# Routing of the swiglu experts inside the stage of the shared experts, in a four-layer ViT tower

**Trace summary.** The page is one execution under the profiler, slowest core; times in us unless marked ns, Lnnn a source line. Parts: engine busy times, 40 slices in busy tenths (PEclk is TensorE's granted clock), DMA queues, the critical chain, the costliest instruction groups (busy, mean ns, idle before and its releaser), DMA issues. The chain is left out here.

```text
span 2740.7 us, 47816 instructions
## 1 busy us (share of the span) xinstructions
PE 2259.8 (82%) x18051; PEld 1993.1 (73%) x18051; DVE 1461.4 (53%) x3510; ACT 889.0 (32%) x1919; POOL 899.7 (33%) x816
## 2 busy tenths in 40 slices
PE   8999986699699659978888869998999977553792
PEld 7888874577588649966666669998999966442692
DVE  1577767466577644228888752222432237846313
ACT  0333337433244223335545411111111113754112
POOL 0323226500200433247675415000111136544424
PEclk9999986699899679988999959999999989555796
DMA  9500000240000435520000051003666631001452
GB/s 263 180 1 1 1 1 19 78 145 2 1 2 2 157 119 174 174 88 14 12 10 6 1 207 46 1 1 130 210 214 211 210 116 36 1 1 44 143 175 88
DMA packets 125725, 225.21 MB, mean 82 GB/s; under 512 B 15862, under 2 KB 96306, under 8 KB 118458
## 3 DMA queue, kind: packets, MB, share of 16 engines
q1 hardware_dynamic: 114938, 203.87, 22.7%
q0 software_dynamic: 10560, 18.29, 2.4%
HBM read 169.06 MB, written 53.02 MB: 81 GB/s over the span
## 5 line engine op out<-in xcount | busy, mean ns | idle before, releaser
L2588 POOL COPY bl_swiglu_w<-ahead_w2swiglu_w 128x1152 f32 x53 | 60.8, 1150 | 468.8 <-PE psum L2632 275.5
L2614 PE MATMUL psum<-bl_swiglu_xt,bl_swiglu_w 128*128 128x128 f32 x1272 | 152.8, 277 | 1.7 <-DVE bl_swiglu_hid L2695 1.1
L2658 ACT ACTIVATE bl_swiglu_sg<-psum 128x384 f32<-128x384 f32 x106 | 52.0, 491 | 310.5 <-PE psum L2621 310.5
L2614 PEld LDWEIGHTS psum<-bl_swiglu_xt,bl_swiglu_w 128*128 128x128 f32 x1272 | 150.9, 194 | 2.3 <-issue 2.3
L2685 DVE COPY bl_swiglu_xt<-psum 128x256 f32<-128x256 f32 x53 | 22.5, 425 | 206.5 <-PE psum L2599 206.5
L2670 ACT ACTIVATE bl_gelu_hid<-psum,bl_gelu_w 128x128 f32<-128x128 f32 x270 | 74.8, 376 | 124.4 <-PE psum L2621 118.6
L2632 PE MATMUL psum<-bl_swiglu_w,bl_swiglu_hid 128*128 128x192 f32 x636 | 112.1, 326 | 0.0
L2778 PE MATMUL psum<-tower_xT,ahead_shared_w 128*128 128x216 f32 x528 | 103.0, 353 | 9.9 <-SPq L123 9.9
L2588 POOL COPY bl_gelu_w<-ahead_w2gelu_w 128x1350 f32 x45 | 61.3, 1364 | 151.0 <-DVE bl_gelu_y L2705 138.0
L2823 DVE TENSOR_TENSOR shared_hid<-shared_sg,psum 128x432 f32<-128x432 f32 x66 | 39.9, 604 | 125.0 <-ACT shared_sg L2814 119.5
L2778 PEld LDWEIGHTS psum<-tower_xT,ahead_shared_w 128*128 128x128 f32 x528 | 98.5, 195 | 10.7 <-SPq L123 10.0
(11 more groups left out here) (682 smaller groups left out, 6121.8 us busy)
## 6 DMA issues: line engine op xcount, KB each, us to landing
bl_swiglu_w<-in_swiglu_w SPq DMA_DIRECT2D x53, 1152.0 KB, 5.2
rows_in<-tower_zeros SPq DMA_DIRECT2D x2, 14592.0 KB, 47.9
bl_gelu_w<-in_gelu_w SPq DMA_DIRECT2D x45, 576.0 KB, 3.8
bl_relu_w<-in_relu_w SPq DMA_DIRECT2D x26, 576.0 KB, 3.8
ahead_w2swiglu_w<-in_swiglu_w SPq DMA_DIRECT2D x1, 9216.0 KB
tok_x<-in_x SPq DMA_DIRECT2D x11, 648.0 KB, 12.2
ahead_w2gelu_w<-in_gelu_w SPq DMA_DIRECT2D x1, 5400.0 KB
bl_swiglu_xr<-rows_in SPq DMA_DIRECT2D x53, 96.0 KB, 2.0
```

Of the source, the lines that this page charges most:

```text
L2588: pool.tensor_copy(w2[:, n % DEEP], w2all[:, e, :].rearrange("p e n -> p (e n)")).then_inc(s_w2, 1)
L2614: pe.matmul(up_tile(n, j, i, side), w[:, o:o + 128], xt[:, n % 2, side, :], start=(i == 0), stop=False, skip_group_check=True)
L2658: act.activation(sg[:, j], bank_pair(n, j)[:, 0, 0:3 * BLOCK].rearrange("p (i n) -> p i n", i=3), ACT.Silu).then_inc(s_silu, 1)
```

**Timings so far.**

| what | value |
|---|---|
| median of 3 runs | 2749.65 us (2745.58 to 2753.35) |
| the profiled execution | 2742.55 us |
| its span in the profile | 2740.7 us |
| mean granted clock of TensorE | 0.869 |
| routing stage, first transpose to next stage's first matmul | 1585.50 to 1633.98 us |
| shared experts, first matmul to last addition | 1633.98 to 1876.5 us |
| first weights of the routed experts asked for | 1877.90 us |

**Computes.**

```python
logits = x @ gate_w.T                      # (tokens, 16)
scores = softmax(logits)
w, idx = top_k(scores, 2)
w = w / (w.sum(-1, keepdims=True) + 1e-8)
shared = mean over 2 of (silu(x @ wg) * (x @ wu)) @ wd
routed = sum over the 2 chosen of w * ((silu(x @ wg[e]) * (x @ wu[e])) @ wd[e])
out = shared + routed
```

**Modification.** The separate routing stage of the swiglu layer is gone. `stage_shared` begins with the transposes of all 11 pairs, copied into `xT` by ScalarE (even pairs) and VectorE (odd pairs), and TensorE waits for all of them ahead of its first expert matmul. The gate's matmuls of pair n stand in `fall(n)`, ahead of its own matmuls, and write to columns 192 and up of the same PSUM bank, which the expert leaves free. The ranks of pair n - 2 follow them. VectorE does the choice for one pair at a time behind the adding of step n; the count, the block bases, the slots and the gates are done in steps 13, 15, 16, 17 and 18. GpSimd scatters each pair when its spots are known. The shared experts' weights have become the stage's own buffers, loaded at its start ahead of the clears and of `load_ahead`. The second half of the gate gets zeros in its first 64 rows, so that both halves are multiplied with 128 rows. `make_route` itself is as before and still serves the other two layers. The diff, cut to its core (new helpers `pick`, `place_rows`, `counted`, `blocks_owned`, `slots_found` and `gates_found` hold the old stage's vector instructions, for one pair at a time):

```diff
-def weights_shared(S, A):
...
     with Stage(nc, "shared", cst) as S:
-        w1, w2 = cst["ahead"]["shared"]
+        w1 = [S.sb(f"w1{x}", [128, 3 * HID]) for x in range(N)]
+        w2 = [S.sb(f"w2{x}", [128, KC, D]) for x in range(N)]
...
-        s_w, s_up, s_silu, s_hid, s_dn, s_acc = S.sems("w", "up", "silu", "hid", "dn", "acc")
+        s_w1, s_w2 = S.sems("w10", "w11"), S.sems("w20", "w21")
+        s_up, s_silu, s_hid, s_dn, s_acc, p_T, c_TA, c_TD, s_line, c_lo, c_m, c_slot, c_all, c_nb, c_d, c_e = S.sems(
+            *"up silu hid dn acc p_T c_TA c_TD line c_lo c_m c_slot c_all c_nb c_d c_e".split())
+        ASK, RANK = 192, 192
+        COUNT, BASES, GATES = NP + 2, NP + 4, NP + 6
...
+        def lifted(p):
+            return S.psum[:, p % 6, 0:2 * C].rearrange("p (k n) -> p k n", k=2)
...
             def _(sp):
-                S.arrived(sp, s_w)
+                for x in range(N):
+                    sp.dma_start(w1[x][:], A["shared_w1"][x]).then_inc(s_w1[x], 16)
+                    sp.dma_start(w2[x][:].rearrange("p k n -> p (k n)"), A["shared_w2"][x]).then_inc(s_w2[x], 16)
+                S.load_ahead(sp)
                 S.clear_before(sp)
...
             def _(pool):
-                send_rows(pool, cst, h, 2, range(NT))
+                for p in range(NP):
+                    pool.wait_ge(c_slot, p + 1)
+                    send_rows(pool, cst, h, TOP, range(2 * p, 2 * p + 2))
...
+                def turn(p):
+                    if p >= 6:
+                        pe.wait_ge((c_TA, c_TD)[p % 2], (p - 6) // 2 + 1)
+                    for k in range(2):
+                        for u in range(G):
+                            o = k * C + u * T
+                            ins = pe.transpose(S.psum[:, p % 6, o:o + T], h[:, 2 * p + u, 64 * k:64 * k + 128], ident[0:T, 0:T])
+                    ins.then_inc(p_T, 1)
...
+                def logits(p, n):
+                    for u in range(G):
+                        cols = slice(p * C + u * T, p * C + u * T + T)
+                        for k in range(2):
+                            pe.matmul(spare(n, 0, T, ASK + u * E, ASK + u * E + E), xT[:, k, cols], wg[:, k, :],
+                                      start=(k == 0), stop=(k == 1), skip_group_check=True)
+                def ranks(p, n):
+                    pe.wait_ge(c_m, p + 1)
+                    got = spare(n, 1, T, RANK, RANK + 2 * E)
+                    pe.matmul(got, before[:], both[:, 2 * p:2 * p + 2], start=True, stop=False, skip_group_check=True)
+                    pe.matmul(got, ones[:], base[:, 2 * p:2 * p + 2], start=False, stop=True, skip_group_check=True)
...
                 def fall(n):
                     x, b = n // NP, n % 2
-                    pe.wait_ge(s_hid, n * 3 + 3)
+                    if n % NP == 0:
+                        pe.wait_ge(s_w2[x], 16)
                     if n >= 2:
                         pe.wait_ge(s_acc, n - 1)
+                    if n < NP:
+                        logits(n, n)
+                    if 2 <= n < NP + 2:
+                        ranks(n - 2, n)
...
+                    pe.wait_ge(s_hid, n * 3 + 3)
...
+                for p in range(NP):
+                    turn(p)
+                pe.wait_ge(c_TA, (NP + 1) // 2)
+                pe.wait_ge(c_TD, NP // 2)
                 rise(0)
...
+                for p in range(0, NP, 2):
+                    act.wait_ge(p_T, p + 1)
+                    act.copy(stored(p), lifted(p)).then_inc(c_TA, 1)
                 for n in range(N * NP):
...
+                    if n == GATES:
+                        act.wait_ge(c_d, 1)
+                        act.activation(lo[:], lo[:], ACT.Exp).then_inc(c_e, 1)
...
                     gather(n)
+                    if n < NP:
+                        pick(n)
+                    if 2 <= n < NP + 2:
+                        place_rows(n - 2)
+                    if n == COUNT:
+                        counted()
+                    if n == BASES:
+                        blocks_owned()
+                    if n == BASES + 1:
+                        slots_found()
+                    if n == GATES + 1:
+                        gates_found()
...
 def expert_layer(kind):
-    first = [make_route(kind)]
-    if kind == "swiglu":
-        first = [([("shared", weights_shared)], first + [stage_shared])]
-    return first + [make_blocks(kind)]
+    return [stage_shared if kind == "swiglu" else make_route(kind), make_blocks(kind)]
...
+                pool.memset(cst["wgswiglu"][0:64, 1, :], 0.0)
```

More of the change, by code:

```diff
@@ L2729 @@
 SHARED = 2
-def weights_shared(S, A):
-    w1 = [S.sb(f"w1{x}", [128, 3 * 768]) for x in range(SHARED)]
-    w2 = [S.sb(f"w2{x}", [128, 6, D]) for x in range(SHARED)]
-    return (w1, w2), [pair for x in range(SHARED) for pair in (
-        (w1[x][:], A["shared_w1"][x]), (w2[x][:].rearrange("p k n -> p (k n)"), A["shared_w2"][x]))]
 def stage_shared(nc, A, h, cst):
@@ L2797, in fall @@
                             ins = pe.matmul(dn[0:T, b, u, 0:D], hid[:, b, k, u * T:(u + 1) * T], w2[x][:, k, :],
[L2798 removed]
+                                            start=(k == 0), stop=(k == KC - 1), skip_group_check=True)
                     ins.then_inc(s_dn, 1)
+                for p in range(NP):
+                    turn(p)
+                pe.wait_ge(c_TA, (NP + 1) // 2)
+                pe.wait_ge(c_TD, NP // 2)
                 rise(0)
@@ L2829, in gather @@
                         dve.wait_ge(s_acc, n)
+                    if n < NP:
+                        asked(n)
+                    if 2 <= n < NP + 2:
+                        ranked(n - 2, n)
+                    if n == COUNT:
+                        K.then(dve.tensor_scalar(nb[:, 0:1], spare(n, 0, E, ASK, ASK + 1), (BLOCK - 1) / 2, 1.0 / BLOCK, ALU.add, ALU.mult))
+                    if n == BASES:
+                        bases(n)
                     for u in range(G):
@@ L2836, in gather, with pick @@
                     ins.then_inc(s_acc, 1)
+                def pick(p):
+                    a, b = 2 * p, 2 * p + 2
+                    dve.wait_ge(c_lo, p + 1)
+                    for t in range(a, b):
+                        ins = dve.max(top[:, t, :], lo[:, t, 0:E])
+                    K.then(ins)
+                    for t in range(a, b):
+                        ins = dve.max_index(idx[:, t, :], top[:, t, :], lo[:, t, 0:E])
+                    K.then(ins)
+                    K.then(dve.tensor_copy(picks[:, a:b, :], idx[:, a:b, 0:TOP]))
+                    K.then(dve.tensor_tensor(chose[:, a:b], iota[:, 0:E].unsqueeze(1).unsqueeze(1).broadcast_to([T, 2, TOP, E]),
+                                             picks[:, a:b, :].unsqueeze(3).broadcast_to([T, 2, TOP, E]), ALU.is_equal))
+                    K.then(dve.tensor_tensor(both[:, a:b], chose[:, a:b, 0], chose[:, a:b, 1], ALU.add))
+                    K.then(dve.tensor_tensor(base[:, a + 1], base[:, a], both[:, a], ALU.add))
+                    dve.sem_inc(c_m, 1)
+                    K.then(dve.tensor_tensor(base[:, b], base[:, a + 1], both[:, a + 1], ALU.add))
+                    if p == NP - 1:
+                        dve.sem_inc(c_all, 1)
@@ new lines, in bases @@
+                def bases(n):
+                    upper = lambda j, rows: spare(n, 0, rows, ASK + j * E, ASK + j * E + E)
+                    K.then(dve.tensor_tensor(past[:, 0], count[:, 0:NB].unsqueeze(2).broadcast_to([1, NB, E]),
+                                             upper(1, 1).unsqueeze(1).broadcast_to([1, NB, E]), ALU.is_ge))
+                    K.then(dve.tensor_scalar(room[:], upper(2, 1), -1.0, float(DEPTH), ALU.mult, ALU.add))
+                    K.then(dve.tensor_scalar(corr[:, 1, :], iota[:, 0:E], float(DEPTH * BLOCK), None, ALU.mult))
+                    K.then(dve.scalar_tensor_tensor(corr[:, 0, :], upper(0, T), float(BLOCK), corr[:, 1, :], ALU.mult, ALU.subtract))
@@ new lines, in blocks_owned @@
+                def blocks_owned():
+                    K.then(dve.tensor_reduce(own[:, 0], past[:, 0], AX, ALU.add))
+                    K.then(dve.tensor_tensor(past[:, 1, :, 0:E - 1], past[:, 0, :, 0:E - 1],
+                                             room[:, 0:E - 1].unsqueeze(1).broadcast_to([1, NB, E - 1]), ALU.mult))
+                    dve.tensor_scalar(owner[:, 0:NB], own[:, 0], E - 1.0, None, ALU.min)
+                    K.then(dve.tensor_reduce(own[:, 1], past[:, 1, :, 0:E - 1], AX, ALU.add))
+                    K.then(dve.tensor_tensor(own[:, 1], own[:, 1], count[:, 0:NB], ALU.add))
+                    dve.tensor_scalar(place[:, 0:NB], own[:, 1], E * DEPTH - 1.0, None, ALU.min)
@@ L2838, in _ @@
+                for p in range(1, NP, 2):
+                    dve.wait_ge(p_T, p + 1)
+                    dve.tensor_copy(stored(p), lifted(p)).then_inc(c_TD, 1)
+                K.then(dve.tensor_copy(base[:, 0], cst["seed"][:, 0:E]))
                 multiply(0)
```

69 lines of the change are left out of this document (66 added, 3 removed).

**After the run.** Change in run time: -1.0%.

The changed kernel took 2718.69 us (median of 4 runs, 2717.23 to 2729.99) against 2748.51 for the kernel before (4 runs, 2745.58 to 2753.35): a ratio of 0.9899, with a 95% interval of 0.9868 to 0.9929. That is 29.8 us less; 2724.6 was forecast, with 2715 to 2741 as the range. Three single executions far outside all others (8623 us of the kernel before, 8453 in e7_clears_late, 3939 in e10_both) are left out of the medians and ratios here.

The account below looks back on a forecast made before the run. Routing was taken as bound by a slow-clocked matmul engine, then a vector chain; shared experts by the matmul engine. 39.6 - 13.7 - 0.9 = 25.0 us less, from median 2749.65 to 2724.6; range 2715 to 2741.

Parts of the forecast that it names:

- Removed: Separate routing stage, from its first transpose to the first shared-expert matmul: 48.5 us of wall time goes.
- In its place: Start of the joined stage: 44 transposes, last copy and hand-over take 8.9 us before the first expert matmul.
- The clock over the first expert matmuls: Start of shared experts: same slow start expected, first 24 matmuls at 7.49 us against 4.65 later.
- Small matmuls: Logits and ranks moved into the shared stage: 132 instructions at 0.10 us plus 0.5, costing 13.7 us.
- The gap of 0.27 us: Ahead of each down-matmul block, where small matmuls stand; two more gaps a pair, 5.9 us, kept for the range.
- Beside it at no cost: Shared-stage steps: vector work, at most 3.3 us a pair, fits a 5.26 us gap; scalar and GpSimd work fits too.
- Weights: First shared expert's 1152 KB, asked for at stage start, land 4.5 us after issue, hidden by transposes: no cost.
- Clears: Start of the next stage's queue: 20 semaphore clears in place of 6 delay the first fetch, 0.9 us.
- Rivals 1 and 3: Shared stage: small matmuls keep 0.235 us each, 2742.4, chance 0.09; clock falls in mixed steps, 2757.6, chance 0.06.
- Rival 2: Mixed steps: vector engine becomes late and holds matmuls up; one us in each of 11 gives 2735.6; chance 0.06.
- Rival 4: Small matmuls: loads not overlapped on the same array rows, 36.0 us in place of 13.2, 2747.4; chance 0.02.
- Rival 5: Start of shared experts: first expert's weights come late, say 4 us after need, 2728.6; chance 0.03.

Follow-up runs that it names:

- e7_clears_late: Changed kernel with the three routed-expert stages clearing old semaphores behind their first fetches, not ahead; 2720.44 us, ratio 0.9894.
- e10_both: Changed kernel with clears behind the first fetches and 26, 20, 20 useless transposes leading in the swiglu, gelu, relu blocks; 2713.26 us, ratio 0.9876.
- e5_two_banks: Changed kernel with its transposes in two PSUM banks in place of six; 2724.46 us, ratio 0.99.
- e9_warm_blocks: Changed kernel with 32, 26, 24 useless identity transposes ahead of the first real one in the swiglu, gelu, relu blocks; 2715.09 us, ratio 0.9891.
- e4_small_twice: Changed kernel with every logit and rank matmul of the mixed steps issued twice; 2732.83 us, ratio 0.993.
- e8_tail_at_end: Changed kernel with the routing tail (counts, bases, blocks, gates) behind all expert matmuls; 2725.37 us, ratio 0.9927.
- e6_weights_late: Changed kernel with the shared weights issued behind the clears of 46 semaphores; 2719.83 us, ratio 0.989.
- e11_changed_again: Changed kernel unedited, run as yardstick on the same chip as three other runs; 2717.83 us, ratio 0.9899.
- e1_again: Changed kernel unedited, run again for a second profile; 2717.94 us, ratio 0.9884.
- e2: Kernel before, with its separate routing stage but all 44 transposes first, in six banks; 2748.74 us, ratio 1.0005.
- e3: Kernel before, with the second half of the logits on all 128 rows, added rows' weights zero; 2744.82 us, ratio 0.9982.

**Why the prediction was right.**

The mechanism was as forecast but for the clock at the start, and the four pieces come to -29.0 where the sum had -25.0.

- *Removed.* 48.5 us of wall time, as read. Right.
- *In its place.* 8.9 was forecast, 8.0 measured. The transposes follow each other at 0.18 us only until the clock rises. The copies kept pace; the vector engine's, which no row had shown, takes 0.61.
- *The clock over the first expert matmuls.* This is the step that was wrong: "I expect the same start again, since over routing, transposes and small matmuls kept the engine 'busy' at 0.50." The 2.8 us that this left out of the sum are most of the difference. Routing had transposes in fours between small matmuls and waits; the new stage has 44 in a row. e5_two_banks, which breaks the row up, brings the slow start back (6.37 us), and e9_warm_blocks shows the effect with transposes and nothing else. The page that the prediction cites beside this step (the Trainium skill, TensorE: Matmul & The Clock Gate, Part 4: PE-mode transpose) says that transposes don't bring the fast clock; here the measurement decides against it, at least for fp32 transposes one behind another.
- *Small matmuls.* 13.7 forecast, 13.0 measured, 0.095 us an instruction (e4_small_twice). Choosing over the same instructions at the slow clock was the decision that carried the size: at 0.235 each the forecast would have been 2742, a gain that can hardly be told from none. The gap of 0.27 us that the prediction counts ahead of each block of down matmuls is one of the weight loads; the matmul row beside it in the earlier trace rows has 0.0, so the matmuls did not stop there. Only the range used it.
- *Beside it at no cost.* Right: the vector engine's part of a pair ended 2.65 us before it was needed, and no further gap opened. e8_tail_at_end prices the cover of the tail at 10.3 us in the stage.
- *Weights.* Right that they hide; e6_weights_late asked 2.6 us later and lost nothing, with 0.2 us to spare. The load was taken too short: 4.5 us from issue to landing in the forecast, 5.2 in the trace. Still later loads weren't tried.
- *Clears.* 0.9 forecast, 1.3 measured. From 6 clears to 20 the first issue moved from 1.2 to 2.46 us behind its barrier: 0.09 us each, slightly above the upper bound of 0.086. Other runs show less: 46 clears moved the first issue by 2.6 us in e6_weights_late, 0.057 each, and 15 took 0.8 us in the relu stage of e7_clears_late, 0.05 each. So the price of one clear is not a constant here, and why is open.
- *The rivals.* Rivals 1 and 3 are ruled out by e4_small_twice, which doubles what they charge for and finds 0.095 us each, no idle time and a clock of 1.00. Rival 2 is ruled out by the changed kernel's own trace: 2.65 us of room in the mixed step, and no idle time of the matmul engine put down to the vector engine anywhere in the stage. Rival 4 (a load in full for each small matmul, 0.27 us in all) is ruled out by the same spacing; the rule that it names stands in the Trainium skill (TensorE: Matmul & The Clock Gate) under The mechanism, not in the section that the prediction gives. Rival 5 did not occur.

The range, 2715 to 2741, held all medians of the changed kernel, but at its low edge: the terms' own range went down to 2718 only, and the three medians are 2718.69, 2717.94 and 2717.83. Two of its single executions in e11_changed_again lie below 2715 (2711.85, 2713.15).

Two things stay open. Why single executions reach this stage more than 13 us apart (1583.56 in e8_tail_at_end, 1597.20 in the profile of the changed kernel) is not settled: the profiled one of the changed kernel had a lower granted clock in the first layer (0.86 between 200 and 300 us, against 0.91 in e1_again and 0.93 in e11_changed_again), and nothing was tried on that. And e2 (+3.8 us inside the traces) and e7 (-3.4) did not show in the medians, which is within what those can tell.

**What to carry to other kernels.**

A chain of small dependent steps can cost most as a stage of its own, where the matmul engine is at half its clock and waits for the vector engine. Here such a stage of 48.5 us became 8.0 us of transposes, and 13.0 us of small matmuls dealt out between matmuls that already run at the full clock; the vector work cost nothing there. Price the moved instructions at the clock of the place they go to, by the nearest row at that clock, and check that each piece on the other engines fits into a gap that the timeline shows. Where spans move by several us from one execution to the next, compare an interval between two named instructions. A stage that must start at the slow clock can be led in by dense transposes that nobody reads, if they last until the matmuls begin; where these wait for another engine in between, as in the gelu blocks, it gains nothing.

**What the runs showed of the hardware.**

- fp32 transposes raised the granted clock when nothing interrupted them. Within the row of 44 it rose from 0.50 to 1.00 in all ten profiles with six banks; with pauses for two banks it stood at 0.50 to their end (e5_two_banks). 24 of them did the same ahead of the relu blocks (e9_warm_blocks).
- Small matmuls alone didn't hold it: in e2_dense_route the engine was busy 1.99 and 2.00 of 2.00 us with logits of 128 and 64 rows in turn from 1592 to 1596, and the clock was 0.94 and then 0.50. Whether logits of 128 rows alone would hold it was not tried. Mixed with expert matmuls, even doubled, they ran at 1.00.
- The small matmul of 108 weight columns and 16 moving ones took 0.095 us at 1.00 with 128 rows each time (e4, where the ranks, with 32 moving ones, took the same), 0.18 at 0.50 with 128 rows each time (e3), 0.235 at 0.50 and 0.145 at the high clock when 128 and 64 rows alternate (before, e2). Its price follows the clock, and alternating the rows costs about 0.05 us more at both. The Trainium skill (TensorE: Matmul & The Clock Gate, LDWEIGHTS (loading the stationary operand)) gives 90 ns for such a load. The time from one small matmul to the next agrees with it at the high clock only, 0.095 against 0.18 us.
- A semaphore clear took 0.05 to 0.09 us on the sync queue (e6, e7 and the changed kernel), and the fetches behind the clears were issued that much later.
